# First chunk of a mixture-of-experts feed-forward in another order: accumulation, weight maxima and token forms

### Which function is being tuned?

```python
x = x + wkv(time_decay, time_first, layernorm(x), ctx)       # (8, 256, 512), a scan over 256 steps
h = layernorm(x)                                             # 2048 tokens x 512
router_logits = h @ gate_w.T
_, sel = top_k(router_logits.sum(axis=0), 2)                 # two of 8 experts, the same for all tokens
rw = softmax(router_logits[:, sel], axis=1)
h1 = gelu(einsum('nd,kdf->knf', h, w1[sel]) + b1[sel])       # 512 -> 2048
y = einsum('knf,kfd->knd', h1, w2[sel]) + b2[sel]            # 2048 -> 512
x = x + einsum('nk,knd->nd', rw, y)
```

### Which lines change?

On VectorE, chunk 0 collects tile 0 of its first block before the maximum of the next W1 is reduced, and tile 1 before the maximum of the next W2; the low parts of token unit 0 come between tiles 2 and 3. On ScalarE the high parts of token unit 0 come right after the second block's gelus and not after the third's. On GpSimd the fourth weight form, which waits for the maximum of W1, moves behind token unit 0. In chunk 1, the four forms of units 2 and 3 are split one by one between the gelu tiles of a group instead of all four at its start.

```diff
--- before.py
+++ after.py
@@ -517,6 +517,8 @@
                 nc.gpsimd.tensor_tensor(wf32[:, S2F], wf32[:, S1F], staged(0, 0), ALU.subtract).then_inc(s_ready, 1)
                 pool.wait_ge(s_ready, (c - 1) * 4 + 2)
                 nc.gpsimd.tensor_tensor(wf32[:, S4F], staged(0, 1), wf32[:, S2F], ALU.subtract).then_inc(s_ready, 1)
+
+            def last_form(c):
                 pool.wait_ge(mx_done, FT + 2 + (c - 1) * 2 + 1)
                 nc.gpsimd.tensor_tensor(staged(1, 0), staged(0, 0), staged(1, 0), ALU.subtract).then_inc(s_ready, 1)
 
@@ -552,11 +554,14 @@
 
             pool.wait_ge(up_mm, FT)
             weight_forms(1)
-            for j in range(2):
-                for k in range(2):
-                    token_forms_of(j, k)
+            token_forms_of(0, 0)
+            last_form(1)
+            token_forms_of(0, 1)
+            for k in range(2):
+                token_forms_of(1, k)
             with pool.Fori(0, NCH - 2) as i:
                 weight_forms(i + 2)
+                last_form(i + 2)
 
 
         @block.scalar
@@ -682,11 +687,15 @@
                     act.wait_ge(down_mm, c * TILES + n * GB + GB)
                     high_hidden(par, n, f)
 
+            def high_token_form(unit, n):
+
+                part, high_out, _ = token_forms(unit // 2, unit % 2)[n]
+                act.wait_ge(xf_ready, unit * 10 + (3, 6, 8, 10)[n])
+                nc.scalar.activation(high_out, part, ACT.Copy).then_inc(xfh_ready, 1)
+
             def high_tokens(unit):
-
-                for n, (part, high_out, _) in enumerate(token_forms(unit // 2, unit % 2)):
-                    act.wait_ge(xf_ready, unit * 10 + (3, 6, 8, 10)[n])
-                    nc.scalar.activation(high_out, part, ACT.Copy).then_inc(xfh_ready, 1)
+                for n in range(4):
+                    high_token_form(unit, n)
 
             def gelu(par, f):
                 nc.scalar.activation(g32[:, f, :], psA[f], ACT.Gelu_apprx_tanh, scale=gsc[:, par, f:f + 1],
@@ -716,6 +725,7 @@
             def plain():
                 start()
                 up(0, 0, 1)
+                high_tokens(0)
                 act.wait_ge(sc_ready, 1 + NS)
                 for n in range(WP):
                     if n >= 3:
@@ -724,7 +734,6 @@
                 for f in range(FT):
                     high_w2(1, f)
                 up(0, 0, 2)
-                high_tokens(0)
                 high_tokens(1)
                 up(0, 0, 3)
 
@@ -752,8 +761,7 @@
                 nc.scalar.activation(g32[:, 0, :], psU[i], ACT.Copy).then_inc(p1_kept, 1)
                 act.wait_ge(p5_mm, g + 1)
                 nc.scalar.activation(g32[:, 1, :], psP3, ACT.Copy).then_inc(p5_kept, 1)
-                if first and j == 0:
-                    high_tokens(2 + i)
+                late = first and j == 0
                 prepared = not (isinstance(c, int) and c == NCH - 1)
                 if prepared and where == 2:
                     act.wait_ge(sc_ready, c + 1 + NS)
@@ -768,17 +776,25 @@
                 nc.scalar.activation(g32[:, 2, :], psU[i], ACT.Copy).then_inc(u2_kept, 1)
                 act.wait_ge(c12_ready, g + 1)
                 activate_one(c, par, j, i, 0, 2, 0, 1, g32[:, 2, :])
+                if late:
+                    high_token_form(2 + i, 0)
                 if prepared and where == 2:
                     act.wait_ge(s_ready, c * 4 + 4)
                     for n in range(4, WP):
                         high_part(1 - par, n)
                 act.wait_ge(c22_ready, g + 1)
                 activate_one(c, par, j, i, 1, 1, 1, 1, g32[:, 1, :])
+                if late:
+                    high_token_form(2 + i, 1)
                 act.wait_ge(c11_ready, g + 1)
                 activate_one(c, par, j, i, 2, 0, 0, 0, g32[:, 0, :])
+                if late:
+                    high_token_form(2 + i, 2)
                 act.wait_ge(c21_mm, g + 1)
                 act.wait_ge(hl_ready, old)
                 activate_one(c, par, j, i, 3, 3, 1, 0, psU[i])
+                if late:
+                    high_token_form(2 + i, 3)
 
             def chunk(c, par, first):
                 for j in range(2):
@@ -1017,11 +1033,15 @@
                 nc.vector.scalar_tensor_tensor(low_out, part, scale[:, par, W1:W1 + 1], high_out,
                                                ALU.mult, ALU.subtract).then_inc(w1l_ready, 1)
 
+            def low_token_form(unit, n):
+
+                part, high_out, low_out = token_forms(unit // 2, unit % 2)[n]
+                dve.wait_ge(xfh_ready, unit * 4 + n + 1)
+                nc.vector.tensor_tensor(low_out, part, high_out, ALU.subtract).then_inc(xfl_ready, 1)
+
             def low_tokens(unit):
-
-                for n, (part, high_out, low_out) in enumerate(token_forms(unit // 2, unit % 2)):
-                    dve.wait_ge(xfh_ready, unit * 4 + n + 1)
-                    nc.vector.tensor_tensor(low_out, part, high_out, ALU.subtract).then_inc(xfl_ready, 1)
+                for n in range(4):
+                    low_token_form(unit, n)
 
             def copy_bias(c, par):
                 nc.vector.tensor_copy(bias[:, par, :], b1c[:, :, :].rearrange("p k f -> p (k f)")
@@ -1150,19 +1170,21 @@
 
             def plain():
                 start()
+                up(0, 0, 1)
+                begin_down(0, 0, 0)
+                collect(0, 0, 0, 0)
                 early_w1(1)
-                up(0, 0, 1)
+                collect(0, 0, 0, 1)
                 early_w2(1)
-                down(0, 0, 0)
-                dve.wait_ge(g_ready, 1)
-                dve.wait_ge(hl_ready, 1)
+                collect(0, 0, 0, 2)
+                low_tokens(0)
+                collect(0, 0, 0, 3)
                 new_scales(1, 1)
                 for n in range(WP):
                     low_part(1, 1, n)
                 for f in range(FT):
                     low_w2(1, 1, f)
                 up(0, 0, 2)
-                low_tokens(0)
                 begin_down(0, 0, 1)
                 collect(0, 0, 1, 0)
                 low_tokens(1)
@@ -1194,8 +1216,7 @@
                         low_part(c + 1, 1 - par, n)
                 begin_down(cd, pd, nd)
                 collect(cd, pd, nd, 0)
-                if first and j == 0:
-                    low_tokens(2 + i)
+                late = first and j == 0
                 if prepared and where == 2:
                     for n in range(3):
                         low_part(c + 1, 1 - par, n)
@@ -1206,6 +1227,8 @@
                 dve.wait_ge(u2_kept, g + 1)
                 nc.vector.tensor_tensor(g32[:, 2, :], psP3, g32[:, 2, :], ALU.add).then_inc(c12_ready, 1)
                 low_of(c, par, j, i, 0, 2, 0, 1)
+                if late:
+                    low_token_form(2 + i, 0)
                 collect(cd, pd, nd, 1)
                 dve.wait_ge(u3_mm, g + 1)
                 dve.wait_ge(p5_kept, g + 1)
@@ -1214,9 +1237,15 @@
                 dve.wait_ge(p1_kept, g + 1)
                 nc.vector.tensor_tensor(g32[:, 0, :], psP2, g32[:, 0, :], ALU.add).then_inc(c11_ready, 1)
                 low_of(c, par, j, i, 1, 1, 1, 1)
+                if late:
+                    low_token_form(2 + i, 1)
                 low_of(c, par, j, i, 2, 0, 0, 0)
+                if late:
+                    low_token_form(2 + i, 2)
                 collect(cd, pd, nd, 2)
                 low_of(c, par, j, i, 3, 3, 1, 0)
+                if late:
+                    low_token_form(2 + i, 3)
                 collect(cd, pd, nd, 3)
 
             def chunk(c, par, first):
```

### What does the profiler show before the change?

How to read it: one execution, slowest core, us unless ns; L and a number is a source line. 1 busy time by engine, 2 the same in 40 slices (tenths; PEclk the granted TensorE clock), 3 DMA queues, 4 the chain that set the end, 5 groups by cost and what they waited for, 6 DMA issues and landing times.

```text
span 786.9 us, 9734 instructions
## 1 busy us (share of the span) xinstructions
PE 702.0 (89%) x3345; PEld 340.9 (43%) x3345; DVE 518.4 (66%) x819; ACT 374.1 (48%) x604; POOL 179.3 (23%) x151
## 2 busy tenths in 40 slices
PE   3355569965799999999999999999999999999998
PEld 2344454422344444444444444444444444444443
DVE  7999977976378676557655765576557656644443
ACT  4456673534245653365336533654365446533330
POOL 3689960545754020002000200020002000000000
PEclk9556768989799999999999999999999999999999
DMA  9200004203000030003000200030003000000112
GB/s 329 102 2 0 1 1 139 102 1 107 1 0 2 1 107 1 1 1 107 1 1 1 107 1 1 1 107 0 0 0 107 0 0 0 0 1 1 54 54 107
DMA packets 17109, 30.45 MB, mean 39 GB/s; under 512 B 800, under 2 KB 2984, under 8 KB 17072
## 3 DMA queue, kind: packets, MB, share of 16 engines
q1 hardware_dynamic: 16896, 29.89, 10.8%
q10 hardware_dynamic: 176, 0.09, 0.0%
HBM read 25.78 MB, written 4.19 MB: 38 GB/s over the span
## 4 chain that ended last, share of the span: by engine, by line
PE 75%; DVE 10%; POOL 8%; ACT 3%; issue 3%; DMA 1%; SPq 0%; DVEq 0%; POOLq 0%; ACTq 0%
PE ps L1388 13%; PE ps L1389 13%; PE ps L1390 13%; PE ps L1412 10%; PE ps L1416 10%; PE ps L1414 10%; POOL arena_s L476 3%; POOL arena_t L461 2%; DVE arena_v L1112 2%; POOL arena_y L470 1%; DVE arena_t L828 1%; DVE bn L796 1%; DVE arena_t L836 1%; DMA xa<-in_x_dram 1%; POOL arena_y L482 1%
## 5 line engine op out<-in xcount | busy, mean ns | idle before, releaser
L1388 PE MATMUL ps<-arena_y,arena_v 128*128 128x512 f16 x512 | 195.8, 382 | 21.4 <-DVE xa L1142 21.4
L1389 PE MATMUL ps<-arena_y,arena_v 128*128 128x512 f16 x512 | 195.7, 382 | 0.0
L1390 PE MATMUL ps<-arena_y,arena_v 128*128 128x512 f16 x512 | 195.6, 382 | 0.0
L1177 DVE SCALAR_TENSOR_TENSOR arena_v<-arena_t,scale,arena_v 128x512 f16<-128x512 f32 x112 | 88.1, 786 | 117.2 <-ACT arena_v L739 117.2
L1142 DVE SCALAR_TENSOR_TENSOR xa<-ps,rwd,xa 128x512 f32<-128x512 f32 x128 | 95.4, 748 | 73.1 <-PE ps L1390 72.3
L735 ACT ACTIVATE arena_t<-arena_t,bias,gsc 128x512 f32<-128x512 f32 x84 | 68.1, 811 | 104.4 <-DVE arena_t L1212 53.7
L1388 PEld LDWEIGHTS ps<-arena_y,arena_v 128*128 128x128 f16 x512 | 50.4, 99 | 83.9 <-DVE xa L1142 22.4
L739 ACT ACTIVATE arena_v<-arena_t,scale 128x512 f16<-128x512 f32 x112 | 81.0, 723 | 4.9
L515 POOL TENSOR_TENSOR arena_s<-stage 128x512 f32<-128x512 f32 x7 | 9.7, 1382 | 317.1 <-DMA stage<-in_L_ffn_w_dram 317.1
L1390 PEld LDWEIGHTS ps<-arena_y,arena_v 128*128 128x128 f16 x512 | 50.5, 99 | 61.4 <-issue 1.9
L1389 PEld LDWEIGHTS ps<-arena_y,arena_v 128*128 128x128 f16 x512 | 50.4, 99 | 60.9 <-issue 1.7
(11 more groups left out here) (184 smaller groups left out, 1169.1 us busy)
## 6 DMA issues: line engine op xcount, KB each, us to landing
stage<-in_L_ffn_w_dram SPq DMA_DIRECT2D x15, 1024.0 KB, 5.1
arena_v<-in_ctx_dram SPq DMA_DIRECT2D x4, 1024.0 KB, 13.8
out_dram<-xa SPq DMA_DIRECT2D x16, 256.0 KB, 2.0
xa<-in_x_dram SPq DMA_DIRECT2D x3, 1024.0 KB, 11.4
xa<-in_x_dram SPq DMA_DIRECT2D x4, 256.0 KB, 3.7
stage<-in_L_ffn_w_dram SPq DMA_DIRECT2D x4, 256.0 KB, 3.5
b2b<-in_L_ffn_b_dram SPq DMA_DIRECT2D x2, 256.0 KB, 6.9
b1rows<-in_L_ffn_b_dram ACTq DMA_DIRECT2D x1, 64.0 KB
```

The lines of the kernel that those rows point to most:

```text
L1177: nc.vector.scalar_tensor_tensor(hl[:, n, f, :], g32[:, slot, :], scale[:, par, HID:HID + 1], hh[:, n, f, :], ALU.mult, ALU.subtract).then ...
L1388: nc.tensor.matmul(psB[t], hid_h, w2h[:, par, f, :], start=(f == 0), stop=False)
L1389: nc.tensor.matmul(psB[t], hid_h, w2l[:, par, f, :], start=False, stop=False)
L1390: last = nc.tensor.matmul(psB[t], hid_l, w2h[:, par, f, :], start=False, stop=(f == FT - 1))
```

### What were the times without the change?

| What | Value |
| --- | --- |
| Time, median of 3 runs (lowest to highest) | 789.67 us (789.07 to 790.58) |
| The profiled execution: its time, its span | 788.68 us, 786.9 us |
| Mean granted TensorE clock | 0.933 |
| PE busy | 702.0 us (89%) |
| DVE busy (VectorE) | 518.4 us (66%) |
| ACT busy (ScalarE) | 374.1 us (48%) |
| POOL busy (GpSimd) | 179.3 us (23%) |
| PE idle before L1388 put down to DVE L1142 | 21.4 us |

### What happened to the run time?

About level: a run takes 0.41% less time than it did.

The kernel after takes 786.27 us against 789.91 us before (medians of 8 runs each); the ratio is 0.9959, with a 95% interval of 0.9947 to 0.9971. It is faster, by 3.6 us in the medians, where 10.7 us were forecast (10.5 and 0.2). The profiled execution has a span of 784.0 us (786.9 before), so the traces show 2.9 us.

What follows compares the result with a forecast made beforehand. TensorE bounds the kernel from chunk 1 on; in chunk 0 VectorE becomes the chain, with TensorE restarting at about 191 to 192 instead of 202.05. The sum: 789.7 - 10.5 - 0.2, about 779 us, range 771.5 to 784.

Steps and rivals of the forecast that it cites:

- 10.7 us were forecast (10.5 and 0.2): Whole kernel: 10.5 us gained at TensorE's restart in chunk 0, and a further 0.2 us subtracted, from 789.7 us.
- The first was forecast at about 4.5 us: TensorE's wait before the first block's last tile in chunk 0: shrinks to roughly 4.5 us, counted inside the 10.5 us.
- the unit freed at about 166 and ready by about 182: Token unit 1 on GpSimd: freed at about 166, during the first block's collecting, ready by about 182, so VectorE stops waiting.
- the low parts of the next weights at about 170.5 us: VectorE in chunk 0: its eleven low parts of the new weights begin at about 170.5 instead of 171.8.
- the restart came at 197.83 instead of 191.5: TensorE before the second block's last tile in chunk 0: restarts at about 191 to 192 instead of 202.05.
- the eleven low parts of the new weights: VectorE, chunk 0: some six slow beside GpSimd (1.63 us each), five fast (0.69 us alone), done at about 184.
- the low parts of the second token unit: VectorE in chunk 0, after the bias and tile 0 at 188.5: these token parts done by 191, tile 1 by 192.
- the last low part just ahead of the third group: Chunk 1: the last low part of unit 3 comes just ahead of the third group and may cost about 0.5 us.
- The way to a slower kernel that was named, at 792 us: All low parts at 1.63 us beside GpSimd, late token forms holding two chunk 1 groups: about 792 us; slower, chance 0.03.

### Why was the prediction wrong?

**Right: where the time can be won.** The two waits of TensorE in chunk 0, 7.44 and 13.93 us, both before the last tile of a block and both for VectorE's collecting of tile 1, are where the change acts. Their sum fell to 14.0 us, and the tile behind the second one starts 4.2 us earlier (197.83 instead of 202.05 us). The first was forecast at about 4.5 us; it is 5.97 us, and a new wait of 2.31 us lies ahead of it, so TensorE stands still in the first block for 0.8 us longer than before.

**Right: VectorE stops waiting for GpSimd and becomes the chain.** The second token unit starts at 170.16 instead of 185.04 us on GpSimd, and VectorE is busy for 51.52 of 52.6 us. The forecast had the unit freed at about 166 and ready by about 182; it was ready at 184.8, which cost nothing, as VectorE came to its low parts only at 192.72.

**Wrong, and the main cause: the size of what the overlap with GpSimd costs.** The prediction let VectorE begin the low parts of the next weights at about 170.5 us; it began them at 176.85, 6.3 us late, and the restart came at 197.83 instead of 191.5. It had priced the overlap for the low parts of the new weights, but not ahead of them. By holding back the one weight form that waits for a maximum, the change also starts the first token unit on GpSimd at 145.97 instead of 152.01 us, right beside VectorE's four low parts of the first W2. Those took 6.47 instead of 2.74 us, a term of 3.7 us that the sum did not hold; with GpSimd held back until they are done, and nothing else changed, the kernel took 781.97 us instead of 786.27, and TensorE restarted 3.65 us earlier. The token parts of the first unit, which now lie beside the start of the second, cost another 1.9 us (3.20 us for two, 1.29 alone), and two tiny operations right behind them took 1.02 and 0.57 us instead of 0.17 and 0.16. These terms come to 6.9 us; the prediction does not say how it arrived at 170.5, so they cannot be set off one by one against the 6.3. Of the three only the 3.7 us was removed by itself in a run.

What was priced, the eleven low parts of the new weights, took 11.8 us instead of the 13.5 of the sum, so the price of one operation was not too low; the stretch in which it falls due was too short. That the delay is 6.3 us at the start of these low parts and at the restart alike is luck: the 1.7 us saved here were lost again in the low parts of the second token unit, forecast at 2.5 us and done in 4.4, as GpSimd had by then begun the third unit (two of them took 3.20 us).

How much the overlap takes in all is shown by the kernel after with GpSimd's operations of the first two units cut to 8 of 512 columns: 774.64 us, 11.6 us less, with the same 51 VectorE instructions busy for 35.70 instead of 51.52 us. Put the other way, the change removes a wait for GpSimd and pays for it on VectorE: with only the collecting moved ahead of the maxima, and no token form moved, the kernel took 785.11 us and TensorE restarted at 198.05 us. So the gain of the change comes from the order of accumulation; the earlier token forms, placed as they are here, add nothing that these runs can measure. The order itself gains by the same mechanism: the later maximum of W1 holds the first token unit back until 159.29 us, and the four low parts of the hidden tiles, 6.52 us beside GpSimd, take 0.75 us each. This is read from the traces; no run takes that effect away by itself. And the earlier forms do pay once GpSimd is held until the low parts of the first W2 are done: 781.97 us (ratio 0.9885 to 0.9920) against 785.11 (0.9929 to 0.9963) with the order alone.

The Trainium skill, page "SBUF — State Buffer", section "Who interferes with whom", says that VectorE and GpSimd share a pair of ports of the SBUF and that "Issue order, not op shape, decides who blocks." In the section "Summary: rules for kernel authors" it adds that of a VectorE operation with two inputs in SBUF and a GpSimd operation that reads SBUF the second to issue waits until the first is done. The trace agrees: four low parts took 6.47 us beside GpSimd and 2.74 us with GpSimd held, and VectorE's collecting, whose one input lies in PSUM, took 0.74 us beside GpSimd at 173.72 us, the same as alone.

**Wrong in size: chunk 1.** About 0.5 us was forecast for the last low part just ahead of the third group, with 0.2 us of it in the total. The wait is 2.06 us where 0.5 us stood before. With the token parts put back together at the start of the groups it is 0.5 us again, and the kernel took 784.58 us.

**The sum.** 4.2 us won at the restart, and 0.3 us in the tile behind it, less 1.5 us in chunk 1, are 3.0 us, against 2.9 us between the two spans.

**The range** went down to 771.5 and up to 784 us. All eleven low parts of the new weights at 1.63 us would have added about 4.4 us to the forecast, which is about the upper end; there was no room in it for a longer first part of the chain, and the measured 786.27 us lie above it. The way to a slower kernel that was named, at 792 us, had the right engines in it but not the right place: not all eleven low parts ran slow (11.8 us for them all), and one group of chunk 1 was held up, not two.

### What carries over to other kernels?

Before work is moved earlier on GpSimd, list what VectorE will be doing at that time, from the first instruction that now overlaps, and take every VectorE operation with two inputs in SBUF at its duration beside GpSimd (here 1.6 instead of 0.7 us). If VectorE is the next to bound the stretch, a wait for GpSimd that disappears can come back in full as slower VectorE work; holding GpSimd back by one semaphore until the critical VectorE operations are done was worth 4.3 us here, where the earlier start without it was worth nothing. The reverse holds too: before an order of VectorE's work is credited with a gain, look at which GpSimd work it has put off. And work put at the end of a group, just ahead of the next group's first wait, costs there even when it fills a gap elsewhere.

### What was not expected of the hardware?

Some of the smallest operations pay as well. In the timeline of VectorE in the kernel after, an operation on one element in each partition takes 0.16 us when it begins just ahead of GpSimd and 1.13 us when GpSimd has just begun, and one on three elements takes 1.02 us (0.17 us before the change):

```profile
164.40 0.16 DVE L1103 SCALAR_TENSOR_TENSOR q<-mx 128x1 f32<-128x1 f32 x1
164.59 1.13 DVE L1106 SCALAR_TENSOR_TENSOR q<-q,mb 128x1 f32<-128x1 f32 x1
...
175.05 1.02 DVE L1010 TENSOR_SCALAR scale<-eb 128x3 int32<-128x3 int32 x1
...
176.16 0.15 DVE L1017 TENSOR_SCALAR gsc<-descale 128x1 f32<-128x1 f32 x1
```

```profile
164.45 1.26 POOL L523 TENSOR_TENSOR stage<-stage 128x512 f32<-128x512 f32 x1 [3.66 <-DVE mx L1100]
...
174.89 1.15 POOL L539 TENSOR_TENSOR decay<-xh 128x512 f32<-128x512 f16 x1
176.00 1.15 POOL L541 TENSOR_TENSOR mask<-xl 128x512 f32<-128x512 f16 x1
```

Each of the two slow ones begins 0.14 to 0.16 us after a GpSimd operation and ends with it (at 165.7 and at 176.1), so what it pays is that operation's rest and not a share of its own length. Not every small operation does: the last of VectorE's lines begins 0.16 us after a GpSimd operation too and takes 0.15 us. ScalarE's copies of the token forms took 0.61 to 0.63 us in all these kernels, beside GpSimd or not.
